# Image 0's single sums and apart order kept past its end, its turn two steps later, and four places for image 1's chunks

### What does this kernel compute?

```python
def _layernorm(x, w, b):
    mean = jnp.mean(x, axis=-1, keepdims=True)
    std = jnp.std(x, axis=-1, keepdims=True, ddof=1)
    return (x - mean) / (std + EPS) * w + b
# _gn: group norm of the image, 32 groups of 8 channels
qkv = jnp.einsum('bchw,oc->bhwo', x, w_qkv) + b_qkv      # x here is _gn(x)
q, k, v = jnp.split(qkv.reshape(b, n, HEADS, -1), 3, axis=-1)
k, v = _layernorm(k, kln_w, kln_b), _layernorm(v, vln_w, vln_b)
kv = jnp.einsum('bnhd,bnhe->bhde', k, v) / n
out = jnp.einsum('bnhd,bhde->bnhe', q, kv)
# result: the image plus out
```

### What does the change do?

- Single sums and the apart order: `SINGLY` goes from 60 to 68, and the apart order gets its own end, `APART` = 72. TensorE makes no sum at step 68; those of steps 64 to 67 come one step later than before in the schedule.
- Image 0's turn comes two steps later on each engine (`later`), and VectorE does its last three parts in one step. The first mixing comes at step 71, and steps 71 and 72 take two mixings each.
- Image 1's chunks lie in four places, the two of `xs` and the two output buffers, which are free until the first mixing is evicted. Image 2's chunks start at step 9 of image 1, where they started at step 5.
- In the apart order ScalarE takes roots directly after the squares.

```diff
-SINGLY = ISTEPS - BATCH
+SINGLY = ISTEPS + BATCH
+APART = SINGLY + BATCH
+PLACES = XSS + OUTS
@@ mixes
+            if s < SHIFT + 4:
+                return range(2 * (s - SHIFT) - 4, 2 * (s - SHIFT) - 2) if s >= SHIFT + 2 else []
             return range(s - SHIFT - (HELD if s == STEPS else 0), s - SHIFT + 1)
+        def chunk_place(n):
+            m = 2 * IUNITS
+            if n < m:
+                return n % PLACES, n // PLACES, n - PLACES
+            return n % XSS, m // PLACES + (n - m) // XSS, n - XSS if n >= m + XSS else m - PLACES + n % XSS
+        def chunk_at(n):
+            i = chunk_place(n)[0]
+            return xs[:, i, :] if i < XSS else o_sb[:, i - XSS, :]
+        def later(b):
+            return 2 if b == 1 else 0
@@ chunks
-            n, first = 2 * IUNITS, STATS_FROM if b else 0
+            n, first = 2 * IUNITS, (0, STATS_FROM + 4, STATS_FROM)[min(b, 2)]
@@ GpSimd
-                if w <= SINGLY:
+                if w <= APART:
@@ ScalarE
+                if k == 0:
+                    act.wait_ge(stats_done, 2 * IUNITS * 2)
...
-                if w == SINGLY:
+                if w == APART:
                     roots(w - 1)
                 if w < STEPS:
                     squares(w)
+                if 1 <= w < APART:
+                    roots(w - 1)
...
-                if j == 1 and 1 <= b <= B:
+                if 1 <= b <= B and j == 1 + later(b):
                     copy_u(b - 1)
-                if 1 <= w < SINGLY:
-                    roots(w - 1)
-                if SINGLY <= w < STEPS:
+                if APART <= w < STEPS:
                     roots(w)
@@ VectorE
+                if b == 1 and j == 1 + later(b):
+                    read_sums(b - 1)
-                if 1 <= w <= SINGLY:
+                if 1 <= w <= APART:
                     sum_squares(w - 1)
...
-                if j == 1 and b >= 1:
+                if j == 1 and b >= 2:
                     read_sums(b - 1)
-                if j == 3 and b >= 1:
+                if b == 1 and j == 2 + later(b):
+                    out_shift(b - 1)
+                    add_diagonal(b - 1)
+                    split_m(b - 1)
+                if j == 3 and b >= 2:
                     split_m(b - 1)
@@ TensorE
-                if 1 <= b <= B and j == 3:
+                if 1 <= b <= B and j == 3 + later(b):
                     multiply_m(b - 1)
                     multiply_shift(b - 1)
...
-                if 1 <= b <= B and j == 2:
+                if 1 <= b <= B and j == 2 + later(b):
                     multiply_u(b - 1)
...
-                if ACC + 2 <= s < SINGLY + ACC + 2:
-                    accumulate(s - ACC - 2, 1)
+                if 4 <= s < ISTEPS + 4:
+                    accumulate(s - 4, 1)
+                if ISTEPS + 5 <= s < SINGLY + 5:
+                    accumulate(s - 5, 1)
                 if SINGLY + ACC < s < STEPS + ACC and (s - ACC) % BATCH == BATCH - 1:
                     accumulate(s - ACC - BATCH + 1, BATCH)
```

More of the change, by code:

```diff
@@ L211, in build @@
         xa_in = [sem(f"xa_in{i}") for i in range(XAS)]
-        xs_in = [sem(f"xs_in{i}") for i in range(XSS)]
+        xs_in = [sem(f"xs_in{i}") for i in range(PLACES)]
         stored = [sem(f"stored{i}") for i in range(OUTS + XSS)]
@@ L314, in load_chunk @@
                 n = (b - 1) * 2 * IUNITS + c
[L315 to L318, removed]
+                i, _, before = chunk_place(n)
+                if before >= 0:
+                    sp.wait_ge(stats_done, 2 * IUNITS + before + 1)
+                sp.dma_start(chunk_at(n), x_v[b, :, c % 2, c // 2 * UNIT:(c // 2 + 1) * UNIT]).then_inc(xs_in[i], 16)
             def store(k):
@@ L324, in store @@
                   .then_inc(stored[out_place(k)[0]], 16)
-            for c in range(XSS):
+            for c in range(PLACES):
                 load_chunk(1, c)
@@ L334, in _ @@
                     for c in chunks(b, j):
-                        if b > 0 or c >= XSS:
+                        if b > 0 or c >= PLACES:
                             load_chunk(b + 1, c)
@@ L416, in _ @@
                     continue
-                if w == SINGLY + 1:
+                if w == APART + 1:
                     scale_v(w - 2)
@@ L629, in chunk_stats @@
                 n = (b - 1) * 2 * IUNITS + c
-                dve.wait_ge(xs_in[n % XSS], 16 * (n // XSS + 1))
-                dve.bn_stats(stats[:, c % 2, c // 2, :], xs[:, n % XSS, :]).then_inc(stats_done, 1)
+                i, before, _ = chunk_place(n)
+                dve.wait_ge(xs_in[i], 16 * (before + 1))
+                dve.bn_stats(stats[:, c % 2, c // 2, :], chunk_at(n)).then_inc(stats_done, 1)
             def channel_stats(b, a):
@@ L766, in _ @@
                     add_bias(w)
-                if 1 <= w <= SINGLY:
+                if b == 1 and j == 1 + later(b):
+                    read_sums(b - 1)
+                if 1 <= w <= APART:
                     sum_squares(w - 1)
-                if 2 <= w <= SINGLY:
+                if 2 <= w <= APART:
                     invert(w - 2)
-                if SINGLY <= w <= STEPS:
+                if APART <= w <= STEPS:
                     invert(w - 1)
-                if j == 1 and b >= 1:
+                if j == 1 and b >= 2:
                     read_sums(b - 1)
-                if j == 3 and b >= 1:
+                if b == 1 and j == 2 + later(b):
[3 more added lines that the diff above has]
+                if j == 3 and b >= 2:
                     split_m(b - 1)
@@ L791, in _ @@
                     fold(b)
-                if SINGLY <= w < STEPS:
+                if APART <= w < STEPS:
                     sum_squares(w)
-                if j == 2 and b >= 1:
+                if j == 2 and b >= 2:
                     out_shift(b - 1)
```

### What does the profiler show before the change?

One profiled execution on the slowest core, in us unless ns is written; L12 is line 12 of the kernel. 1 busy time (PEld: TensorE's weight loads), 2 busy tenths in 40 slices (PEclk: granted clock), 3 DMA queues, 4 the chain that ended last, 5 costly groups with the idle time before them and its releaser, 6 DMA issues.

```text
span 2219.7 us, 62640 instructions
## 1 busy us (share of the span) xinstructions
PE 2144.5 (97%) x25916; PEld 1083.6 (49%) x25916; DVE 1658.5 (75%) x2251; ACT 1655.8 (75%) x2650; POOL 1429.9 (64%) x2066
## 2 busy tenths in 40 slices
PE   3899899999999999999999999999999999999989
PEld 2444445455544555545555455455554455554544
DVE  6899888886888768887788868888688876666610
ACT  4677777777777777777777777777777777777745
POOL 1688866666666666666666666666666666666610
PEclk7999999999999999999999999999999999999999
DMA  8233157763666547674576645676466653443335
GB/s 337 72 102 106 57 164 219 218 202 121 210 218 221 181 136 217 217 220 156 161 227 211 218 131 183 216 222 199 123 210 210 219 179 128 133 130 125 111 141 200
DMA packets 205228, 391.33 MB, mean 176 GB/s; under 512 B 19344, under 2 KB 20624, under 8 KB 204944
## 3 DMA queue, kind: packets, MB, share of 16 engines
q1 hardware_dynamic: 203520, 385.95, 54.5%
q10 hardware_dynamic: 1424, 1.38, 0.2%
HBM read 253.04 MB, written 134.22 MB: 174 GB/s over the span
## 4 chain that ended last, share of the span: by engine, by line
PE 81%; DVE 9%; DMA 4%; issue 2%; POOL 2%; ACT 1%; SPq 1%; POOLq 0%; ACTq 0%; DVEq 0%
PE prod L852 15%; PE prod L854 15%; PE prod L853 15%; PE blend L887 10%; PE blend L888 9%; PE blend L889 9%; PE acc L870 6%; DVE kv L683 3%; DVE sigma L691 3%; DVE stats L631 2%; DMA out<-o_sb 1%; DMA ring<-in_x 1%; DMA xa<-in_x 1%; DMA xs<-in_x 1%; POOL ring L386 1%
## 5 line engine op out<-in xcount | busy, mean ns | idle before, releaser
L683 DVE TENSOR_TENSOR kv<-prod,bias 128x960 f32<-128x960 f32 x512 | 591.4, 1155 | 260.7 <-PE acc L870 140.3
L507 ACT ACTIVATE sq<-kv 128x960 f32<-128x960 f32 x512 | 514.5, 1005 | 347.4 <-DVE kv L683 293.5
L852 PE MATMUL prod<-w_hi,ring 128*128 128x480 f16 x2048 | 750.1, 366 | 21.2 <-POOL ring L386 18.4
L854 PE MATMUL prod<-w_hi,ring 128*128 128x480 f16 x2048 | 749.5, 366 | 1.4 <-issue 1.4
L853 PE MATMUL prod<-w_lo,ring 128*128 128x480 f16 x2048 | 749.5, 366 | 0.0
L691 DVE TENSOR_REDUCE sigma<-sq 128x64 f32<-128x960 f32 x512 | 587.4, 1147 | 148.6 <-ACT sq L507 146.9
L402 POOL TENSOR_TENSOR kv<-kv,sig_kv 128x512 f32<-128x512 f32 x512 | 543.2, 1061 | 89.2 <-DVE sig_kv L697 87.8
L386 POOL TENSOR_TENSOR ring<-xa,ring 128x512 f16<-128x512 f32 x448 | 520.3, 1161 | 0.0
L391 POOL TENSOR_TENSOR kv<-sigma,eps_h 128x64 f32<-128x64 f32 x512 | 167.9, 328 | 506.4 <-ACT sigma L513 503.9
L525 ACT ACTIVATE o_sb<-blend,shift,out_scale 128x512 f32<-128x512 f32 x480 | 367.4, 766 | 56.3 <-PE blend L889 27.7
L887 PE MATMUL blend<-ring,m_hi 128*128 128x512 f16 x1024 | 390.0, 381 | 4.6 <-DVE m_lo L719 2.7
(11 more groups left out here) (135 smaller groups left out, 1046.0 us busy)
## 6 DMA issues: line engine op xcount, KB each, us to landing
out<-o_sb SPq DMA_DIRECT2D x480, 256.0 KB, 3.7
xs<-in_x SPq DMA_DIRECT2D x448, 256.0 KB, 3.6
xa<-in_x SPq DMA_DIRECT2D x224, 512.0 KB, 4.5
ring<-in_x SPq DMA_DIRECT2D x16, 1024.0 KB, 18.5
out<-xs SPq DMA_DIRECT2D x32, 256.0 KB, 2.0
ring<-in_L_conv_w_qkv ACTq DMA_DIRECT2D x1, 768.0 KB
ring<-in_tables ACTq DMA_DIRECT2D x1, 190.0 KB
tab<-in_tables ACTq DMA_DIRECT2D x1, 128.0 KB
```

The source lines that it names most:

```text
L507: nc.scalar.activation(sq[:, :].rearrange("p (t h j) -> p t h j", t=GT, j=J), kv[:, s % KVS, :, :, 0:J], ACT.Square).then_inc(squared, 1)
L683: dve.tensor_tensor(kv[:, s % KVS, :, :, 0:J], prod[:, 2 * (s % 2):2 * (s % 2) + 2, 0:KV].rearrange("p t (h j) -> p t h j", j=J), bias[:, ...
L852: pe.matmul(o, hi, w_hi[:, a, :], start=a == 0, stop=False)
L854: ins = pe.matmul(o, lo, w_hi[:, a, :], start=False, stop=a == HALVES - 1)
```

### How fast was the old version?

| | before |
|---|---|
| median of 3 runs (lowest to highest), us | 2222.27 (2220.25 to 2225.74) |
| profiled execution: time, us / span of its core, us | 2221.42 / 2219.7 |
| granted TensorE clock, mean of the span | 0.992 |
| TensorE matmul busy, us | 2144.5 (97%) |
| VectorE busy, us | 1658.5 (75%) |
| ScalarE busy, us | 1655.8 (75%) |
| GpSimd busy, us | 1429.9 (64%) |

### Faster or slower?

Change in run time: -0.24%.

| | before | after |
|---|---|---|
| median of 6 runs (lowest to highest), us | 2221.26 (2219.90 to 2225.96) | 2216.34 (2213.30 to 2218.01) |
| profiled execution: time, us / span, us | 2221.42 / 2219.7 | 2217.35 / 2215.6 |
| TensorE matmul busy, us | 2144.5 | 2144.9 |
| VectorE busy, us | 1658.5 | 1657.5 |
| ScalarE busy, us | 1655.8 | 1650.9 |

The ratio of the times is 0.9976, 95% interval 0.9965 to 0.9987, so the change wins 2.9 to 7.8 us. The busy times hardly change, ScalarE's most, by 4.9 us. What changed is when engines wait.

A forecast was written before the change was run, and what follows sets the result against it. Later images were taken as bound by TensorE's work, so gains come before about 310 us: about 5 us at the crossing plus about 3 us of chunk waits, 8 us, from 2222.3 to 2214.5 us, range 2210 to 2219.5 us.

The forecast's parts named there:

- The likelier of the forecast's outcomes: Whole kernel: faster by over 0.3%, chance 0.53, against 0.42 for within 0.3% and 0.05 for slower.
- TensorE never waits from about 310 us on: After the crossing TensorE is always busy, so any gain must come earlier, while image 0 has no mixing.
- the crossing has some 6.4 us of waits and 5 us of them are won: Steps 60 to 73: 53.67 us against 47.2 us of TensorE work, some 6.4 us waits; gain about 5 us.
- the stall that is left at the new crossing: At step 72 only the change of order should still stall TensorE, by an estimated 1.5 us.
- charged TensorE the same work at the crossing before and after: Steps 60 to 73: TensorE's work counted as 47.2 us before; no added work was set against the gain.
- fall under projections: Image 0's turn, at the crossing, was to be covered by TensorE's projections, leaving only the change of order to stall.
- four places for image 1's chunks win about 3 us of the 3.8 us of waits: Image 0's projection: VectorE waited 3.8 us in four pieces for chunk transfers; about 3 us should go.
- The feared slower end: Four mixings in two steps crowd ScalarE's evictions; steps 69 to 77 each lose 1.7 us, time 2229 us; slower: chance 0.05.

### Why was the prediction right, and which of its steps missed?

The forecast was 2214.5 us, about 8 us won, with 2210 to 2219.5 us as range; 2216.34 us were measured, 4.9 us less than before by the medians and 5.3 us by the ratio of 0.9976. Direction and range were right. The likelier of the forecast's outcomes, faster by over 0.3% (chance 0.53), did not come: the gain is 0.24%, within the 0.3% that were given 0.42. The main cause is that two groups of waits ahead of TensorE's unbroken work went away: VectorE's 3.8 us for chunk transfers while image 0 is projected, and 3.4 of the 6.9 us that TensorE waited at the crossing from image 0 to image 1 (steps 60 to 73). Of the 3.4 us, 1.2 us went to more work of TensorE, dearer sums in the main.

- That TensorE never waits from about 310 us on, so that the gain must come before, held in the main. TensorE still stood idle for 15.5 us of the 1906.13 us from step 73 to the end before, and for 18.2 us of the 1907.06 us after. So 0.9 us of what was won early was lost again there, and the rest arrived at the end.
- That the crossing has some 6.4 us of waits and 5 us of them are won was the step that failed, in its second half. TensorE's waits there were 6.9 us before, close to the forecast. But 3.5 us of waits were left where 1.5 us were forecast, and 2.2 us were won. The mis-sized term is the stall that is left at the new crossing. It was put at 1.5 us, for the change of order alone, where VectorE, ScalarE and GpSimd stop finishing a step in the one after it (the apart order) and finish it within itself. 2.1 us of the stall is one wait, at the batch that sums steps 68 to 71. The change of order delays step 71 by a round over ScalarE, GpSimd and VectorE, and that batch asks for step 71 at once. With the sums made step by step up to step 72, where the change stops at 68, this wait came down to 0.5 us, and steps 60 to 77 took 66.8 in place of 68.0 us. A second wait, 1.0 us, was not in the forecast at all, which had the turn (the making of one matrix from image 0's sums) fall under projections: the turn's second product waits for ScalarE's copy of u, which stands behind the evictions in ScalarE's list for that step.
- The forecast also charged TensorE the same work at the crossing before and after. It was busy 46.85 us there before and 48.05 us after, mostly since the sums of steps 60 to 67 were two batches and are eight single ones now (1.1 us): 3.4 us of waits less 1.2 us of work are the 2.2 us won.
- Keeping the apart order up to step 72 moved the change of order and its cost. With the apart order ended at step 60 again, steps 60 to 67 took 25.5 in place of 20.5 us, but by step 73 only 1.5 us of the 5 us were left, since TensorE then found its data ready at the batch and at the turn's second product.
- That four places for image 1's chunks win about 3 us of the 3.8 us of waits was right in kind. In the two traces the projection of image 0, steps 0 to 60, is 4.64 us shorter, and with nothing but the four places put into the kernel before it is 4.55 us shorter, 186.96 us. None of the five kernels with four places shows a wait for a chunk from 60 to 240 us. But the 3.8 us were read in one execution, and the other two kernels with two places, both with ScalarE's roots directly after its squares, show 1.3 and 0.4 us. Whether the roots' position shortens these waits or they differ from one execution to the next stays open. With the mean of the three two-place stretches, 189.5 us, the gain of the places is 2.6 us, an estimate from three executions of three kernels. With the crossing's 2.2 us that makes 4.8 us, close to the 4.9 us of the medians, though the interval of 2.9 to 7.8 us doesn't test it that finely. The kernel before with the four places alone won 2.7 us (ratio 0.9988, 0.9978 to 0.9997), and the change without them 2.2 us (0.9990, 0.9980 to 0.9999).
- The feared slower end, four mixings in two steps crowding ScalarE, was nearly nothing: 0.4 us of waiting for an eviction.
- The profiled execution after starts step 0 at 70.16 us in place of 68.39 us. Nothing shows this as a cost of the change: the kernel before with nothing but its roots moved starts at 70.15 us, and holding back the change's two additional chunk loads leaves the start at 70.11 us.

### What carries over to other kernels?

Here the change of a pipeline from one order to another delayed one step by a round over the engines. Moving it elsewhere moved the cost, and it was cheap only where the consumer did not ask for that newest step at once (0.5 in place of 2.1 us). Count the waits that a change leaves, and the work that it adds, as carefully as the waits that it takes away, by walking the new schedule for every hand-over between engines, the small copies at the end of a list included. Don't take a wait for a transfer from one execution as a fixed price: it was 0.4 to 3.8 us in three nearly equal kernels, while the crossing took 51.51 us in all three kernels that share its order and the four places, and 51.85 us in the one with two places, where the granted clock fell.

### What did the runs show of the hardware that was not expected?

The setup's 32 small matmuls (96 x 60) took 4.24 us in the profile before and 4.95 us in the change without its four places, and 7.08 us in the six other profiles, one of a two-place kernel and five of four-place kernels. Where they take 7.08 us VectorE waits about 2 us for what follows them, and step 0 comes at 69.84 to 70.52 us; otherwise it comes at 67.70 to 68.39 us. The timeline of TensorE, before and then after:

```profile
25.04 4.24 PE L812 MATMUL prod<-ring 96*128 96x60 f32 x32
...
32.61 1.96 PE L824 MATMUL prod<-ring 1*128 1x480 f32 x2
```

```profile
25.37 7.08 PE L842 MATMUL prod<-ring 96*128 96x60 f32 x32
...
35.78 1.96 PE L854 MATMUL prod<-ring 1*128 1x480 f32 x2
```

The granted clock as recorded does not explain it. Busy times of the stretches from 25 to 30 and from 30 to 40 us, before and then after; the third number from the end is the granted clock:

```profile
25.00:30.00 5.00, 5.00 (x43) 4.87 (x43) 3.64 (x7) 3.90 (x14) 4.01 (x6) 0.82 1.03 410
...
30.00:40.00 10.00, 5.49 (x32) 2.63 (x29) 7.18 (x14) 8.28 (x23) 0.00 (x0) 0.50 1.03 410
```

```profile
25.00:30.00 5.00, 5.00 (x25) 4.98 (x25) 3.65 (x7) 3.77 (x13) 3.83 (x6) 1.00 1.03 410
...
30.00:40.00 10.00, 7.75 (x46) 5.23 (x45) 6.00 (x9) 5.23 (x15) 0.18 (x1) 1.00 1.03 410
```

The later setup matmuls take the same 1.96 us in both, though one record stands at the level of 1.2 GHz (0.50) and the other at that of 2.4 GHz (1.00), and the slower small matmuls stand under the higher clock. The profile before also shows what either level costs: seven of its small matmuls are under way in each half microsecond from 25.5 to 28 us, under a granted clock of 1.00, and four in that from 28.5 to 29 us, under 0.50. In the profile after it is three to five in each half microsecond from 25.5 to 32.5 us, about the pace of 0.50 under a record of 1.00. So TensorE was probably at its lower level there throughout, which no record shows; the time of the same instruction is here the better witness. The Trainium skill, "TensorE: Matmul & The Clock Gate", section "What's actually happening", states that the number of slow matmuls at a kernel's start differs from run to run of the same kernel. The eight profiles here, of eight kernels with the same setup, agree as far as the small matmuls go, with 4.24, 4.95 and six times 7.08 us.
